# E products behind the second token unit, two ScalarE evictions moved, layer 1 of two steps around the last variance

## The diff under test

On TensorE the E products move from ahead of the last two keep-clock matmuls to behind token unit 1, with VectorE's copy of their result, and `token_rows(0)` waits for that copy. In block 0, state 2 comes ahead of the scores of block 1, on both engines. On ScalarE the first exponent moves behind the queries' evictions of block 10, and the first bias rows ahead of those of block 13; one Sqrt of one element for each partition is added behind the square of block 10. In the expert steps, layer 1 of steps 2 and 3 is issued behind layer 2 of step 0, with the last variance between them; before, they stood ahead of layer 2 of steps 1 and 2.

```diff
@@ -75,6 +75,7 @@
         s2_bc = sb("s2_bc", [128, EXP, D])
         eps_ln = sb("eps_ln", [128, 1])
         eps_bn = sb("eps_bn", [128, 1])
+        root_first = sb("root_first", [128, 1])
         id64, mask, ones, c_mat = [dup[:, i, :] for i in range(4)]
 
 
@@ -444,12 +445,13 @@
                 if m + 1 < NG:
                     queries(m + 1, 0)
                 values(m, 0)
-                if m == HOOK:
-                    exponent(0)
+                if m == HOOK + 3:
+                    bias_rows(0, f_bank)
                 if m + 1 < NG:
                     queries(m + 1, 1)
-                if m == HOOK + 3:
-                    bias_rows(0, f_bank)
+                if m == HOOK:
+
+                    exponent(0)
                 if m == 0:
                     act.wait_ge(wr_loaded, 32)
                     nc.scalar.activation(wr_s[:, :], wr_nat[:, :], ACT.Copy, scale=1.0 / B).then_inc(wr_done, 1)
@@ -458,6 +460,9 @@
                     hidden1(0)
                 if m >= 1:
                     square(m - 1)
+                if m == HOOK:
+
+                    nc.scalar.activation(root_first[:, :], eps_ln[:, :], ACT.Sqrt)
                 values(m, 1)
                 if m >= 1:
                     root(m - 1)
@@ -507,8 +512,6 @@
                         at = a_w[ROWS[half], :, 16 * r:16 * r + 16].rearrange("p t (d e) -> p t d e", e=2)
                         last = nc.vector.tensor_copy(at[:, :, :, d2], src[ROWS[d2]])
                 last.then_inc(a_dve, 1)
-            dve.wait_ge(e_mm, 1)
-            nc.vector.tensor_copy(e_c[:, :, :, :].rearrange("p a h d -> p (a h d)"), bank[f_bank][:, :]).then_inc(e_done, 1)
             dve.wait_ge(a_act, 2)
             dve.wait_ge(a_dve, 2)
             nc.vector.tensor_reduce(a_pad[:, :], a_w[:, STRIDE:PATCH, :].rearrange("p t d -> p d t"), AX.X,
@@ -606,6 +609,8 @@
 
             tokens(0)
             tokens(1)
+            dve.wait_ge(e_mm, 1)
+            nc.vector.tensor_copy(e_c[:, :, :, :].rearrange("p a h d -> p (a h d)"), bank[f_bank][:, :]).then_inc(e_done, 1)
             tokens(2)
             token_rows(0)
             tokens(3)
@@ -687,12 +692,10 @@
                     gate_rows(0, f_bank)
                 if m >= 1:
                     sum_rows(m - 1)
-                if 1 <= m < NG - 2:
+                if m + 2 < NG:
                     states(m + 2)
                 if m + 1 < NG:
                     mask_scores(m + 1, 0)
-                if m == 0:
-                    states(2)
                 if m + 3 < NG:
                     token_rows(m + 3)
                 if m == 0:
@@ -969,7 +972,11 @@
                 mm(bank[at][:, :], bo2[:, :, :].rearrange("p a d -> p (a d)"),
                    gate_t[:, FT * hf:FT * hf + FT]).then_inc(wbo_mm, 1)
 
-            keep_clock(1)
+            keep_clock(2)
+            pe.wait_ge(a_act, 2)
+            pe.wait_ge(a_dve, 2)
+            tokens(0)
+            tokens(1)
             pe.wait_ge(const_loaded, 32)
             pe.wait_ge(e_loaded, 32)
             for var in range(2):
@@ -978,12 +985,8 @@
                         at = D * (HP * var + hp)
                         last = mm(bank[f_bank][ROWS[half], at:at + D], e_nat[:, hp, half ^ var, :], c_mat[0:64, :])
             last.then_inc(e_mm, 1)
-            keep_clock(2)
-            pe.wait_ge(a_act, 2)
-            pe.wait_ge(a_dve, 2)
-            tokens(0)
-            tokens(1)
             tokens(2)
+            pe.wait_ge(e_done, 1)
             token_rows(0)
             pe.wait_ge(q_loaded, 32)
             pe.wait_ge(q_dup, 1)
@@ -1129,10 +1132,10 @@
                 if 1 <= m < NG - 2:
                     state(m + 2)
                 inter(m, 1)
+                if m == 0:
+                    state(2)
                 if m + 1 < NG:
                     scores(m + 1, 0)
-                if m == 0:
-                    state(2)
                 values(m, 1)
                 if m >= 1:
                     variance(m - 1)
@@ -1144,11 +1147,13 @@
             residual(NG - 1)
             for s in range(NS):
                 n, ep = s // EP, s % EP
-                if s >= 1 and s + 1 < NS:
+                if s >= 3 and s + 1 < NS:
                     layer1(s + 1)
                 layer2(s)
                 if s == 0:
+                    layer1(2)
                     variance(NG - 1)
+                    layer1(3)
                 if s == 5:
 
                     pe.wait_ge(h2w_done, 2 * 4 + 2)
```

More of the change, by code:

```diff
@@ L446, in _ @@
                 values(m, 0)
+                if m == HOOK + 3:
+                    bias_rows(0, f_bank)
+                if m + 1 < NG:
+                    queries(m + 1, 1)
                 if m == HOOK:
                     exponent(0)
-                if m + 1 < NG:
-                    queries(m + 1, 1)
-                if m == HOOK + 3:
-                    bias_rows(0, f_bank)
                 if m == 0:
```

## The computation

```python
xf = jnp.fft.rfft(patches, axis=-2, norm='ortho')        # patches of 16 steps, stride 8
h = concat(real, imag) @ W.T                             # (8, 1024, 64)
# attention
qs = jnp.einsum('bti,hij->bhtj', s, Q)
Omega = jnp.einsum('bhtj,buj->bhtu', qs, s) * mask
es = jnp.einsum('hij,buj->bhui', E, s)
r = jnp.einsum('bhtu,bhui->bti', Omega, es)
h = _layernorm(h + r)
# experts
w = jax.nn.softmax(jnp.mean(x, axis=0) @ Wr + br, axis=-1)
h1 = relu(_bn(einsum('bfd,edh->bfeh', x, W1) + b1))
h2 = relu(_bn(einsum('bfeh,ehk->bfek', h1, W2) + b2))
y = einsum('bfeh,ehd->bfed', h2, Wo) + bo
out = _layernorm(x + einsum('bfed,fe->bfd', y, w))
```

## Where the time went without the edit

| | |
|---|---|
| time, median of 3 runs | 354.43 us (353.58 to 356.72) |
| profiled execution | 354.47 us, span 352.7 us |
| TensorE busy | 327.9 us, 93% |
| VectorE busy | 211.9 us, 60% |
| ScalarE busy | 173.5 us, 49% |
| GpSimd busy | 57.2 us, 16% |
| granted TensorE clock, mean | 0.979 |

### Its profile

The page is one execution under the profiler, slowest core; times in us unless marked ns, Lnnn a source line. Parts: engine busy times, 40 slices in busy tenths (PEclk is TensorE's granted clock), DMA queues, the critical chain, the costliest instruction groups (busy, mean ns, idle before and its releaser), DMA issues. The chain is left out here.

```text
span 352.7 us, 11591 instructions
## 1 busy us (share of the span) xinstructions
PE 327.9 (93%) x5027; PEld 222.7 (63%) x5027; DVE 211.9 (60%) x365; ACT 173.5 (49%) x309; POOL 57.2 (16%) x129
## 2 busy tenths in 40 slices
PE   8159999999999999999999999899899999999993
PEld 4036899889698888888878766585442333333431
DVE  0210433663767777887767777365685576667763
ACT  1200445324645656655555765356656566556721
POOL 0000001012222233233231122100031101110100
PEclk9759999999999999999999999999999999999999
DMA  7993695500100000000000006000000320000001
GB/s 223 390 394 97 184 400 197 196 5 11 23 2 4 2 5 2 6 2 4 2 2 2 4 6 123 2 2 2 2 0 2 99 55 31 32 30 2 32 30 59
DMA packets 10629, 23.45 MB, mean 66 GB/s; under 512 B 4892, under 2 KB 7236, under 8 KB 9556
## 3 DMA queue, kind: packets, MB, share of 16 engines
q1 hardware_dynamic: 8098, 21.56, 17.9%
q10 hardware_dynamic: 2482, 1.16, 1.3%
HBM read 20.58 MB, written 2.13 MB: 64 GB/s over the span
## 5 line engine op out<-in xcount | busy, mean ns | idle before, releaser
L774 PE MATMUL bank<-x_sb,a_w 64*64 64x256 f32 (+1 forms) x1024 | 56.6, 371 | 0.0
L716 DVE SCALAR_TENSOR_TENSOR h2w<-bank,nb,w_bc 128x512 f32<-128x512 f32 x64 | 44.8, 746 | 18.1 <-PE bank L774 17.7
L774 PEld LDWEIGHTS bank<-x_sb,a_w 64*64 64x64 f32 x1024 | 47.3, 133 | 8.7 <-issue 1.4
L388 ACT ACTIVATE w_t<-bank 128x512 f32<-128x512 f32 x63 | 34.3, 595 | 32.2 <-PE bank L774 32.2
L567 DVE TENSOR_TENSOR o_sb<-bank,dup 128x512 f32<-128x512 f32 x64 | 41.2, 686 | 7.8 <-PE bank L774 7.0
L363 ACT ACTIVATE s_t<-bank 64x256 f32<-64x256 f32 x32 | 19.7, 616 | 51.9 <-PE bank L774 51.6
L414 ACT ACTIVATE h<-bank,scb 128x512 f32<-128x512 f32 x32 | 24.9, 777 | 30.5 <-PE bank L774 30.4
L522 DVE COPY s_t<-bank 64x256 f32<-64x256 f32 x32 | 19.4, 605 | 31.4 <-PE bank L774 31.1
L272 POOL TENSOR_TENSOR g_sb<-g_sb,st_sb 128x64 f32<-128x64 f32 x60 | 19.3, 321 | 114.0 <-DVE st_sb L543 81.3
L774 PE MATMUL bank<-s_t,q_w 64*64 64x256 f32 x512 | 37.0, 383 | 0.6 <-ACT q_sb L375 0.6
L774 PE MATMUL bank<-h,w_s 64*64 64x512 f32 x256 | 36.7, 595 | 0.6 <-ACT h L414 0.3
(11 more groups left out here) (105 smaller groups left out, 380.9 us busy)
## 6 DMA issues: line engine op xcount, KB each, us to landing
x_sb<-in_x SPq DMA_DIRECT2D x8, 1152.0 KB, 7.0
x_sb<-in_x SPq DMA_DIRECT2D x8, 896.0 KB, 11.4
w_bc<-w_dram SPq DMA_DIRECT2D x4, 512.0 KB, 7.3
result<-o_ln SPq DMA_DIRECT2D x8, 256.0 KB, 2.1
g_bc<-in_L_ffn_g ACTq DMA_DIRECT2D x1, 256.0 KB, 13.5
s_bc<-in_L_ffn_v ACTq DMA_DIRECT2D x1, 256.0 KB, 14.3
wg<-in_L_tok_W ACTq DMA_DIRECT2D x2, 72.0 KB
wg<-in_L_tok_W SPq DMA_DIRECT2D x2, 72.0 KB
```

The lines of the kernel that those rows point to most:

```text
L388: nc.scalar.activation(dst, bank[w_bank[j]][:, :].rearrange("p (k h t) -> p k h t", k=2, h=HP), ACT.Copy).then_inc(w_done, 1)
L716: nc.vector.scalar_tensor_tensor(h2w[:, n % 2, j, ep, :], bank[z2_bank(s, j)][:, :], nb2[:, ep:ep + 1], w_bc[:, ep, cols], ALU.max, ALU.mu ...
L774: return nc.tensor.matmul(o, lhs_t, rhs, start=start, stop=stop, skip_group_check=True)
```

## Forecast, written ahead of the run

The prediction took the kernel to be bound by TensorE, 93% busy but idle or slow at its front. Gains of 14.3 + 1.65 + 0.8 + 0.2 = 17.0 us gave 337.5 us, range 334.5 to 342 us.

## Timing with the edit

The kernel now needs 4.7% less time.

The changed kernel took 337.78 us, median of 4 runs (337.30 to 339.79), against 354.52 us for the kernel before (4 runs, 353.58 to 356.72). The ratio is 0.953, 95% interval 0.9472 to 0.9588: faster by 16.7 us. The profiled span went from 352.7 to 336.1 us, 16.6 us less. TensorE's busy time fell by 3.6 us only (327.9 to 324.3 us), so most of the gain is time in which TensorE did nothing.

What follows compares the result with a forecast made beforehand.

Steps and rivals of the forecast that it cites:

- the front: Start of the kernel: token work starts 15.3 us earlier, less 1.0 us for the E products behind unit 1; net 14.3 us.
- the smallest term: Blocks 10 to 13 and expert steps: the exponent's move, early Sqrt table and two layer-1 steps get 0.2 us together.
- TensorE stood still for data that it did not need yet: Front of TensorE: E products, held by a constant's transfer, started at 21.75 us and the first token unit only at 27.31.
- When x lands: Front: the first half of x (2.36 MB) lands at 12 us, the second (1.8 MB) at 17 us.
- The other side: Front: shared transfers land x's first half near 27 us, time about 358 us; no chance of its own, slower by over 1% 0.02.
- x would be the new releaser: Front of TensorE: the token units need x, whose first half was put at 12 us.
- the second half would land before unit 1 asks for it: Front: the second half of x (1.8 MB) lands at 17 us, before token unit 1 needs it.
- The cost of the E products in their new place: Behind token unit 1: the E products take an estimated 1.0 us at full clock, half of their 1.97 us.
- The clock holds over a short pause: Front of TensorE: with one idle microsecond the clock should hold, since it fell only after a longer pause.
- The wait of the outputs for the bias eviction: Block 13: the bias eviction now comes before the queries' evictions, so all of the outputs' 1.65 us wait goes.
- State 2 ahead of the scores: Block 0: removes up to the 0.83 us wait at 96.23 us, counted as 0.8 us.
- Exponent, table and layer-1 steps: Blocks 10 to 13 and expert steps: 0.2 us together, because VectorE paces that stretch.

## Review

### Why the prediction was right, and how its steps came out

The forecast was 337.5 us (334.5 to 342), built as 14.3 + 1.65 + 0.8 + 0.2 = 17.0 us; measured were 337.78 us and a span 16.6 us shorter. The total is closer than its terms, and that is partly luck: the front was put 1.05 us too large, and the smallest term 0.63 us too small.

**The main cause, and it was forecast: TensorE stood still for data that it did not need yet.** In the kernel before, 32 small matmuls on E stood ahead of the token work. They waited 11.47 us, until 21.75 us, for small constants that were loaded beside x. In the kernel after, the first half of x releases TensorE at 13.22 us. With the E products behind token unit 1, the first unit started there instead of at 27.31 us. That move alone, which also drops one keep-clock matmul, brought 354.9 to 341.61 us. It is the waiting and not the place: with the E products left in place but their data loaded ahead of x, the kernel took 341.39 us, with all its keep-clock matmuls. And it is mainly the waiting and not the fallen clock: with TensorE kept busy through the wait, the median was 354.52 us, and the executions in which the clock held took 351.6 to 352.0 us, 2 to 3 us less than the kernel before. In the traces the wait went from 11.47 to 1.75 us, 9.7 of the 14.09 us by which the first unit starts earlier. The rest is the work at half clock behind the wait (E products and keep-clock matmuls together 5.6 us) that moved away or now runs at full clock. Waiting for E alone and not for the identity, which those matmuls don't read, brought 2.95 us at an unchanged clock.

The Trainium skill, "DMA: Bandwidth & Descriptors", section "Rules for kernel authors", advises to issue a DMA early and to wait on its semaphore late. The change does the second half of that, and this case's trace agrees: 32 matmuls moved behind 13.6 us of other work no longer wait.

**When x lands: mis-sized.** The prediction put the first half of x at 12 us, from 2.05 MB moved by 9 us, 390 GB/s and an assumed 0.7 MB of constants. TensorE was released by x at 13.22 us in the profiled execution, and at 12.95 and 12.97 us in two kernels with the same front. The step was 1.2 us too early. By 13.22 us the DMA had moved some 3.6 MB (222 GB/s over 9 us and 390 GB/s over 4.2 us), 1.3 MB beside the 2.36 MB of the first half of x and not 0.7 MB; which transfers these were was not separated. Together with the next point it makes the front 13.25 us instead of 14.3 us. The other side, a first half of x near 27 us, is out. That x would be the new releaser, and that the second half would land before unit 1 asks for it, were both right: no wait stands inside the 13.61 us of the first two units.

**The cost of the E products in their new place: right.** An estimate of 1.0 us was made by halving 1.97 us; from the first unit to the first scores, the kernel after takes 0.84 us longer than the kernel before. Its trace shows them between the units at 1.03 us, overlapped at both ends.

**The clock holds over a short pause: right in this kernel.** The prediction said that a pause of one microsecond would not cost the clock. The pause was 1.75 us, and the granted clock stayed at 1.00. As a rule it would be wrong: in the kernel with twelve more keep-clock matmuls the granted clock fell to 0.50 behind a pause of 1.46 us and the E products.

**The wait of the outputs for the bias eviction: right, a little small.** It was given 1.65 us and brought 1.83 us. ScalarE had evicted two query banks first (1.08 us) although the outputs behind them only needed the bias rows' bank. With the old order put back in the changed kernel, that bank was complete 1.06 us before ScalarE began the queries' banks, and the wait of 1.65 us was back. The further 0.18 us are the overlap of the outputs' first matmuls with the queries' last, which a wait between them prevents: they now start 0.92 us behind the start of a queries' group that takes 1.11 us.

**State 2 ahead of the scores: right, a little large.** It was given 0.8 us and brought 0.66 us: of the wait of 0.83 us for `st_sb`, 0.18 us are left as a wait for `s_tok`. It was not run by itself.

**Exponent, table and layer-1 steps: the step that was under-sized.** They were given 0.2 us together, with the reason that VectorE paces that stretch. The stretch with the exponent and the early table brought 0.43 us, the one with the layer-1 steps 0.40 us. The first happens in blocks 10 to 13, where TensorE was busy for 31.23 of 32.38 us and VectorE for 23.52 us, so the reason did not cover it. These are the timelines of ScalarE and of the wait behind it, first before:

```profile
188.09 1.28 ACT L419 ACT_TABLE_LOAD   x1
...
189.52 1.07 ACT L375 ACTIVATE q_sb<-bank 128x512 f32<-128x512 f32 x2
...
194.88 1.28 ACT L402 ACT_TABLE_LOAD   x1
196.18 0.95 ACT L402 ACTIVATE std<-bank,eps_ln 64x256 f32<-64x256 f32 x2
...
198.29 1.11 PE L774 MATMUL bank<-s_t,q_w 64*64 64x256 f32 x16 [0.56 <-ACT q_sb L375]
```

and after:

```profile
175.08 1.09 ACT L376 ACTIVATE q_sb<-bank 128x512 f32<-128x512 f32 x2 [0.93 <-PE bank L777]
176.19 1.28 ACT L420 ACT_TABLE_LOAD   x1
...
178.83 1.28 ACT L465 ACT_TABLE_LOAD   x1
180.13 0.20 ACT L465 ACTIVATE root_first<-eps_ln 128x1 f32<-128x1 f32 x1
...
181.36 1.09 PE L777 MATMUL bank<-q_sb,g_sb 64*64 64x256 f32 x16 [0.18 <-ACT w_t L389]
```

Both loads stay. Before, the second one stood ahead of the root and the query banks behind it, and TensorE waited 0.56 us for `q_sb`. Now it comes early, and what is left is a wait of 0.18 us for `w_t`: 0.38 of the 0.43 us. With ScalarE's old order put back in the changed kernel the wait for `q_sb` was there again, 0.55 us. No wait of TensorE stands behind the exponent's load in the kernel before, so the gain is the early Sqrt table's as far as the traces show. The Trainium skill, "ScalarE: Activation LUTs", section "What ACT_TABLE_LOAD costs", gives about 1283 ns for a load, and the trace agrees with 1.28 us.

For the layer-1 steps, whose share is read from the traces alone, VectorE did limit the gain. In the kernel before:

```profile
255.89 1.41 DVE L716 SCALAR_TENSOR_TENSOR h2w<-bank,nb,w_bc 128x512 f32<-128x512 f32 x2 [0.31 <-PE bank L774]
```

The chain of waits of the kernel after in that stretch (start, duration, what):

```profile
237.96 2.73 DVE h2w L719 x4
240.69 1.67 DVE rstd L578
...
242.38 0.42 DVE x_t L580
242.80 2.65 DVE h2w L719 x4
```

The early layer 1 lets the first two steps' VectorE work run without a pause (2.73 us in one piece), where before VectorE waited 0.31 us for TensorE between them. From there the chain is VectorE's until the second logits.

### What to carry to other kernels

A matmul whose operands come late holds everything behind it on TensorE; look at what the first real work waits for, and whether what stands behind has its data already. Where a wait names one transfer, ask if the instruction reads it: here the late constants cost 13 us, of which 3 us were for a transfer that shared the semaphore and that nobody there read. Moving the work and loading its data first were worth the same here (341.61 and 341.39 us), so take the one that costs less elsewhere.

Where a small eviction and a long one become ready at nearly the same time, evict first what the next matmul group waits for. Here the small one was even ready first, and ScalarE stood still beside it.

### What the runs showed of the hardware

- With TensorE busy on keep-clock matmuls from 9.14 us to 20.6 us, a pause of 1.46 us and then the 32 small E products, the granted clock fell to 0.50 from 24 to 26 us. In the kernel after, a pause of 1.75 us ahead of the token units cost nothing. What tells the two apart was not tested.
- In the same execution the clock fell again in block 13, next to the outputs' wait of 1.65 us for the bias eviction. The windows of that kernel:

```profile
219.00:222.40 3.40, 1.76 (x18) 0.55 (x16) 1.19 (x2) 2.37 (x5) 0.73 (x1) 0.90 0.00 0
222.40:225.50 3.10, 3.09 (x32) 1.88 (x36) 0.00 (x0) 0.00 (x0) 0.00 (x0) 0.56 0.00 0
```

The outputs' 32 matmuls took 3.27 us there, against 1.96 us in the kernel before, whose clock was 1.00 around the same wait. The same wait of 1.65 us thus cost a further 1.31 us in the one execution and nothing in the other.
- The same transfer of 64 KB took 18.2 us from issue to landing when it was issued from ScalarE's queue beside 8 MB of x on SyncE's, and 2.9 us when it was issued ahead of x on SyncE's.
